# One kernel, one change: spare rows zeroed once instead of behind the tokens, and routing tables computed with the tiles on the partitions

## The chip, the cores and the metric

The kernel runs on one core of a Trainium2 chip. The metric is the device time in microseconds of one execution. The kernel before takes 1585.46 us, the median of three runs (1585.33 to 1586.87). The profile comes from one further execution of 1589.83 us.

## The reference, cut to what matters

Two decoder layers over x of 16 sequences x 100 rows x 256, with a context of 361 rows per sequence. After every part the input is added and a layer norm (no scale) follows.

```python
x = norm(x + causal_self_attention(x))           # 16 heads of 16, rotary projections
x = norm(x + cross_attention(x, ctx))            # 361 keys per sequence
x = norm(x + experts_0(x))                       # 8 experts, 256 -> 1024 -> 256, relu(g) * u
x = norm(x + gated_recurrence(x))
x = norm(x + cross_attention(x, ctx, mask))
x = norm(x + experts_1(x))                       # 16 experts, 256 -> 256 -> 256, norm and gelu

def experts(x):                                  # both: the two best experts of each token
    p = softmax(x @ Wr + br)
    w, e = top_k(p, 2)
    w = w / sum(w)                               # experts_0 adds eps, experts_1 clips the sum
    return sum(w[k] * expert[e[k]](x) for k in (0, 1))
```

Each expert works row by row, so that what stands in the unused rows of a tile touches no result.

## The kernel before, in words

The stages follow each other, with a barrier of all engines between them: self-attention (`sa`), cross-attention 0 (`xa0`), experts 0 (`ff0`), recurrence (`rec`), cross-attention 1 (`xa1`), experts 1 (`ff1`) and the last combine (`fin`). Within a stage each engine has its own written order; `pipeline` runs a `body` once per sequence `i`, some bodies ahead and some behind, the middle ones in a hardware loop (in the self-attention the first loop body is `i` = 4 and the last is 11). Semaphores tie the engines together.

Tokens reach their experts through a table of rows in DRAM, `xs`: every one of 16 experts has room for `CAP` = 1728 rows of 256 floats (1 KB), and behind them stand 128 spare rows (`SPARE`), which the self-attention clears from a zeroed tile (L304). In a cross-attention GpSimd writes each finished sequence into `xs` with two indirect DMAs (L1108), by the slots that VectorE worked out. The expert stage then reads whole tiles of 128 rows. Before, the 128 rows behind the last token of each expert were filled with zeros once the counts were known: `tails` (L1509 to L1517) works out where, and `fill_tails` (L1492 to L1498) on SyncE, ScalarE and GpSimd loads each position into a register and issues one copy of the 128 spare rows per expert, 8 in the first cross-attention and 16 in the second. SyncE waits for all of them at the end of the stage (L1502), behind the wait for the scatters (L1040).

Which tile belongs to which expert, and at which row it starts, is worked out by VectorE in `tile_rows` (L1519 to L1553), after the last sequence. There are 32 tiles in the first expert stage and 40 in the second, and the comparison of every tile with every expert lies in the free dimension of one partition: 256 or 640 elements per instruction. The results are three rows of integers on partition 0 (`r.expert`, `r.row`, `r.end`), which the engines of the next stage load into registers.

In the self-attention SyncE's body `i` does, in this order: the load of `x` for sequence `i` + 4 (L272), after GpSimd's `xb` of body `i`; the store of the result of sequence `i` - 2 (L289); at `i` = 3 a wait for the first two stores (L292) and two loads for the next stage (L659); at `i` = 0 the weights of the next stage (L170), the context, and the clearing of the spare rows (L304). All of these DMAs go through SyncE's one queue. TensorE's body `i` turns `x` of sequence `i` + 2 (L424), after its load has landed; VectorE's body `i` writes the normed rows of sequence `i` - 2 (L608) once the store of `i` - 4 has landed.

Of the kernel before, what the change touches and what calls it, by code (L numbers as in the profile page):

```python
# [179 lines left out]
def self_attention(nc, dram, x_in, x_out, xs, bd, lead):  # L180
# [68 lines left out]
    cleared, fb_in, fb_hi_done, fb_lo_done, fb_out = (st.sem(n) for n in ("cleared", "fb_in", "fb_hi", "fb_lo", "fb_out"))  # L249
    xs_spare = xs[SPARE:].rearrange("(r k) d -> r k d", r=ZERO_ROWS)  # L250

    with st.block() as block:
        @block.sync
        def _(sp):
# [5 lines left out]
            def body(at):  # L260
# [52 lines left out]
            sp.wait_ge(cleared, 16)  # L313
# [351 lines left out]
class Lead(Stage):  # L665
# [157 lines left out]
    def project_queries(self, pe, at, wr=None):  # L823
# [95 lines left out]
def cross_attention(nc, name, lead, x_out, routes, xs, dram, following=None):  # L919
# [59 lines left out]
    tables = TileTables(st, routes, iota, ones, pT[0][0:1, :, :, :].rearrange("p h c n -> p (h c n)"))  # L979
# [23 lines left out]
    with st.block() as block:  # L1003
        @block.sync
        def _(sp):
            for t, n in ((wr, f"{routes.name}_wr"), (br, f"{routes.name}_br"), (rank_in, "before"), (iota, "iota")):
                sp.dma_start(t.ap(), dram[n]).then_inc(s["r_in"], 16)
# [28 lines left out]
            tables.fill_tails(sp, xs, 0)  # L1036
# [4 lines left out]
            tables.wait_filled(sp)  # L1041

        @block.gpsimd
        def _(pool):
# [29 lines left out]
            def body(at):  # L1074
# [26 lines left out]
                if isinstance(i, int) and i == -1:  # L1101
                    pool.wait_ge(s["r_in"], 64)
# [7 lines left out]
            tables.fill_tails(pool, xs, 2)  # L1110

        @block.tensor
        def _(pe):
# [127 lines left out]
            tables.count(pe, ps_o[0:ROWS, 0:E])  # L1241

        @block.scalar
        def _(act):
# [44 lines left out]
            tables.fill_tails(act, xs, 1)  # L1289

        @block.vector
        def _(dve):
# [81 lines left out]
            def route(p, at):  # L1374
# [20 lines left out]
                if p == 3 and isinstance(i, int) and i == SEQS + 2:  # L1395
                    tables.tails(dve, ps_o[0:ROWS, 0:E])
# [40 lines left out]
            tables.tile_rows(dve)  # L1437
# [5 lines left out]
class Routes:  # L1443


    def __init__(self, nc, stack, name, experts, tiles):
# [10 lines left out]
        self.end, self.tail = (sb(n, [P, experts], I32) for n in ("end", "tail"))  # L1457
# [4 lines left out]
class TileTables:  # L1462
# [4 lines left out]
    SHARE = 3, 2, 3  # L1467

    def __init__(self, st, routes, iota, ones, room):
        self.routes, self.iota, self.ones = routes, iota, ones  # L1470
# [3 lines left out]
        self.one = sb("one", [1, E])  # L1474
        self.nt, self.nt2 = sb("nt", [ROWS, E], I32), sb("nt2", [ROWS, E], I32)
        self.tot, self.endf, self.begin, self.tailf = (sb(n, [1, E]) for n in ("tot", "endf", "begin", "tailf"))
        self.past, self.inside, self.at = (room[:, n * T * E:(n + 1) * T * E].rearrange("p (t e) -> p t e", t=T) for n in range(3))
        self.i128, self.ef, self.ef2, self.base, self.live, self.spare, self.row = (room[:, 3 * T * E + n * T:3 * T * E + (n + 1) * T] for n in range(7))
        self.one_set, self.counted, self.tails_done, self.step, self.done = (st.sem(f"tb_{n}") for n in ("one", "counted", "tails", "step", "done"))
        self.filled = [st.sem(f"tb_filled{k}") for k in range(3)]  # L1480
# [7 lines left out]
    def part(self, n):  # L1488
        unit = self.routes.experts // 8
        return range(unit * sum(self.SHARE[:n]), unit * sum(self.SHARE[:n + 1]))  # L1490

    def fill_tails(self, eng, xs, n):  # L1492

        E = self.routes.experts
        eng.wait_ge(self.tails_done, 1)
        for e in self.part(n):
            row = eng.value_load(self.routes.tail[0:1, e:e + 1], min_val=0, max_val=E * CAP - P)
            eng.dma_start(xs[bass.ds(row, P), :].rearrange("(a r) d -> a (r d)", a=16), xs[SPARE:SPARE + P, :].rearrange("(a r) d -> a (r d)", a=16)).then_inc(self.filled[n], 16)  # L1498

    def wait_filled(self, eng):  # L1500
        for n in range(3):
            eng.wait_ge(self.filled[n], 16 * len(self.part(n)))  # L1502

    def then(self, dve, ins):
        self.steps += 1
        ins.then_inc(self.step, 1)
        dve.wait_ge(self.step, self.steps)

    def tails(self, dve, ps):  # L1509

        E, r = self.routes.experts, self.routes
        self.steps = 0
        dve.wait_ge(self.counted, 1)
        dve.tensor_copy(self.tot[:, :], ps[0:1, :])
        self.then(dve, dve.tensor_scalar(self.nt[:, :], ps, float(P - 1), None, ALU.add))
        self.then(dve, dve.tensor_tensor(self.tailf[:, :], r.room[0:1, :], self.tot[:, :], ALU.add))
        dve.tensor_copy(r.tail[0:1, :], self.tailf[:, :]).then_inc(self.tails_done, 1)  # L1517

    def tile_rows(self, dve):  # L1519

        E, T, r = self.routes.experts, self.routes.tiles, self.routes

        def by_tile(a):
            return a.unsqueeze(1).to_broadcast([1, T, E])

        def by_expert(a):
            return a.unsqueeze(2).to_broadcast([1, T, E])

        def then(ins):
            self.then(dve, ins)  # L1530

        dve.wait_ge(self.one_set, 1)
        one = self.iota[0:1, :]
# [6 lines left out]
        then(dve.tensor_tensor(self.begin[:, :], self.endf[:, :], r.ntf[0:1, :], ALU.subtract))  # L1540
        dve.tensor_tensor(self.inside, by_tile(self.begin[:, :]), by_expert(one[:, 0:T]), ALU.is_le)
        dve.tensor_reduce(self.ef, self.past, AX.X, ALU.add)
        then(dve.scalar_tensor_tensor(self.tot[:, :], self.begin[:, :], -float(P), r.room[0:1, :], ALU.mult, ALU.add))
        dve.tensor_tensor(self.at, by_tile(self.tot[:, :]), by_expert(self.i128), ALU.add)
        dve.tensor_scalar(self.ef2, self.ef, float(E - 1), None, ALU.min)
        then(dve.tensor_tensor(self.inside, self.inside, self.past, ALU.subtract))
        dve.tensor_copy(r.expert[0:1, :], self.ef2)
        dve.tensor_reduce(self.live, self.inside, AX.X, ALU.add)
        then(dve.tensor_tensor(self.at, self.inside, self.at, ALU.mult))
        dve.tensor_scalar(self.spare, self.live, -float(SPARE), float(SPARE), ALU.mult, ALU.add)  # L1550
        then(dve.tensor_reduce(self.base, self.at, AX.X, ALU.add))
# [1115 lines left out]
```

## Time and profile before

| | us |
|---|---|
| median of 3 runs | 1585.46 |
| the profiled execution | 1589.83 |
| its span, first to last instruction | 1588.2 |
| TensorE busy, share of the span | 83% |
| VectorE busy | 61% |
| GpSimd busy | 52% |
| ScalarE busy | 38% |

Busy shares are averages over seven unlike stages. The page also cuts the span into 40 slices of 39.7 us each and gives, for each slice, TensorE's busy tenths, the granted clock, and what the DMA engines moved. The slices of the self-attention, the first five or six, read 110, 39, 23, 18, 31 and 151 GB/s; the mean over the whole span is 120 GB/s. All times below are microseconds from the start of the span. A sequencer's own instructions are marked with a q (SPq, POOLq); those of GpSimd's indirect DMAs count as work of the engine.

### The profile page before, as it was taken

How to read it: one execution, taken by the hardware profiler on the slowest of the kernel's cores; microseconds unless marked ns; L12 is line 12 of the kernel's file. 1: busy time of each engine (PE TensorE's matmuls, PEld its weight loads, DVE VectorE, ACT ScalarE, POOL GpSimd, SP SyncE). 2: the span in 40 equal slices, each digit the busy share in tenths (PEclk: the TensorE clock that was granted, in tenths of full speed). 3: DMA queues.
4: the chain of work that ended last, by engine and by line, in shares of the span. 5: the costliest groups of instructions: out<-in, count | busy, mean ns of one | idle time of the engine just before them, and what ended most of it. 6: DMA issues, size and time to landing. Idle time of an engine off the chain costs nothing. (4 is left out here: it accounts for less than half of the span.)

```text
span 1588.2 us, 37438 instructions
## 1 busy us (share of the span) xinstructions
PE 1312.2 (83%) x11474; PEld 1110.4 (70%) x11475; DVE 967.5 (61%) x3120; ACT 608.0 (38%) x1397; POOL 830.1 (52%) x860
## 2 busy tenths in 40 slices
PE   7999969999988289999999588699989994589920
PEld 6888848888877168787888587589888893356610
DVE  2777745777766554333444388567879884345536
ACT  1444425555444122222222298254444441134310
POOL 1522447777754346666650378576767743112256
PEclk7999989999998589999999799899999996689965
DMA  3100156666672531242100232576666642822223
GB/s 110 39 23 18 31 151 185 178 182 178 168 205 62 199 148 36 106 157 108 36 26 24 81 103 68 145 206 185 184 168 177 170 103 82 343 72 76 76 83 103
DMA packets 123559, 190.31 MB, mean 120 GB/s; under 512 B 36718, under 2 KB 108062, under 8 KB 120862
## 3 DMA queue, kind: packets, MB, share of 16 engines
q1 hardware_dynamic: 102306, 105.55, 23.3%
q10 hardware_dynamic: 11632, 46.74, 10.4%
q0 software_dynamic: 9488, 36.35, 6.7%
q8 instruction: 71, 1.16, 0.3%
q14 instruction: 62, 0.51, 0.1%
HBM read 133.88 MB, written 57.80 MB: 121 GB/s over the span
## 5 line engine op out<-in xcount | busy, mean ns | idle before, releaser
L1261 ACT ACTIVATE xa_m_pT<-xa_m_ps_t 121x400 f32<-121x400 f32 (+1 forms) x384 | 180.7, 504 | 196.5 <-PE xa_m_ps_t L1142 192.1
L1142 PE MATMUL xa_m_ps_t<-xa_qs,xa_ks 112*121 112x200 f32 (+1 forms) x768 | 158.1, 312 | 11.1 <-POOL xa_qs L1070 9.1
L1123 PE MATMUL xa_m_ps_s<-xa_ks,xa_qs 96*100 96x362 f32 x512 | 137.2, 350 | 33.6 <-PEq L155 21.2
L1070 POOL TENSOR_TENSOR xa_qs<-xa_m_nzT,xa_w_pick 16x800 fp32r<-16x800 f32 x64 | 98.7, 1543 | 103.5 <-ACT xa_m_nzT L1249 67.8
L1142 PEld LDWEIGHTS xa_m_ps_t<-xa_qs,xa_ks 112*121 112x121 f32 (+1 forms) x768 | 129.9, 191 | 23.3 <-issue 7.9
L1303 DVE TENSOR_REDUCE xa_m_nmx<-xa_m_ps_s 100x2 f32<-100x722 f32 x128 | 115.0, 905 | 49.3 <-PE xa_m_ps_s L1123 47.7
L1311 DVE CUSTOM_DVE_ANT_0 xa_m_junk<-xa_m_ps_s,xa_mb 100x361 bf16<-100x361 f32 x256 | 125.4, 530 | 11.8 <-issue 11.7
L1885 DVE TENSOR_TENSOR ff_h<-ff_ps_u,ff_rg 128x512 f32<-128x512 f32 x64 | 44.3, 692 | 119.9 <-PE ff_ps_u L1803 77.5
L1833 PE MATMUL ff_ps_y<-w_split,ff_hT_hi 128*128 x256 | 99.3, 420 | 7.0 <-DVE ff_hT_lo L1889 5.2
L1108 POOL DMA_INDIRECT xs<-xa_m_xo,r_slot x64 | 65.8, 1028 | 74.1 <-DVE r_slot L1406 64.3
L2364 POOL TENSOR_TENSOR ff_rstd<-ff_ve,ff_minus_half 128x1 f32<-128x1 f32 x40 | 30.6, 766 | 130.7 <-DVE ff_ve L2467 130.7
L1123 PEld LDWEIGHTS xa_m_ps_s<-xa_ks,xa_qs 96*100 96x100 f32 x512 | 73.5, 171 | 36.1 <-issue 34.7
L1858 ACT ACTIVATE ff_hT_hi<-ff_ps_h 128x512 fp32r<-128x512 f32 x64 | 38.4, 599 | 145.4 <-PE ff_ps_h L1812 145.4
L1803 PE MATMUL ff_ps_g<-w_split,ff_xT_hi 128*128 x256 | 85.4, 415 | 5.1 <-POOL w_split L1705 3.9
L1803 PE MATMUL ff_ps_u<-w_split,ff_xT_hi 128*128 x256 | 82.8, 405 | 0.0
L1853 ACT ACTIVATE ff_rg<-ff_ps_g 128x512 f32<-128x512 f32 x64 | 38.3, 598 | 103.5 <-PE ff_ps_g L1803 103.5
L1210 PE MATMUL xa_m_ps_o<-xa_m_pT,xa_va 121*32 121x100 f32 (+1 forms) x3072 | 75.7, 255 | 0.4 <-DVE xa_m_y L1339 0.3
L345 POOL TENSOR_TENSOR sa_rot<-sa_pc,sa_psn 128x300 f32<-128x300 f32 x16 | 13.1, 822 | 113.4 <-DVE sa_psn L613 113.4
L1834 PE MATMUL ff_ps_y<-w_split,ff_hT_lo 128*128 x256 | 72.4, 283 | 0.0
L1140 PE MATMUL xa_m_ps_t<-xa_m_mbT,xa_m_maskid 121*121 121x400 bf16 (+1 forms) x192 | 66.9, 348 | 5.4 <-POOL xa_qs L1070 3.6
L1210 PEld LDWEIGHTS xa_m_ps_o<-xa_m_pT,xa_va 121*32 121x32 f32 (+1 forms) x3072 | 68.6, 112 | 3.7 <-issue 0.7
L1833 PEld LDWEIGHTS ff_ps_y<-w_split,ff_hT_hi 128*128 128x128 f32 x256 | 48.6, 190 | 25.5 <-issue 16.9
(336 smaller groups left out, 3832.6 us busy)
## 6 DMA issues: line engine op xcount, KB each, us to landing
xa_ks<-kd ACTq DMA_DIRECT2D x180, 181.0 KB, 3.6
kd<-xa_kp SPq DMA_DIRECT2D x64, 362.0 KB, 3.6
w_raw<-in_ff_w POOLq DMA_DIRECT2D x4, 3072.0 KB, 10.7
xa_ctx<-in_ctxT SPq DMA_DIRECT2D x32, 361.0 KB, 4.5
xa_qs<-qd SPq DMA_DIRECT2D x192, 50.0 KB, 2.1
ff_x<-xs SPq DMA_DIRECT2D x72, 128.0 KB, 2.0
w_first<-in_ff_w POOLq DMA_DIRECT2D x3, 3072.0 KB, 10.4
ys<-ff_y SPq DMA_DIRECT2D x72, 128.0 KB, 1.7
```

The costliest lines, as they stand in the source:

```text
L1070: pool.tensor_tensor(qs[k][rows, h, :, :, :].rearrange("p r g n -> p (r g) n"), nzT[h][rows, :].unsqueeze(1).to_broadcast([ONES, 8, ROWS]) ...
L1108: pool.indirect_dma_start(xs, bass.IndirectOffsetOnAxis(ap=routes.slot[:, k, i - 3:i - 2], axis=0), xo[at.slot(-3)][:, :], None).then_inc( ...
L1123: done = pe.matmul(ps_s[0:ROWS, 2 * (p % 2) + r, 0:KEYS_EVEN], qs[at.slot(1)][0:PACK, p // 4, r, p % 4, :], ks[k][0:PACK, p, :], start=Tru ...
L1140: pe.matmul(bank, maskid[0:kn, 0:kn], mbT[k][0:kn, c, :].unsqueeze(1).to_broadcast([kn, 4, ROWS]), start=True, stop=False)
L1142: done = pe.matmul(ps_t[0:kn, u % 2, g * 2 * ROWS:(g + 1) * 2 * ROWS], ks[k][0:PACK + ONES, 2 * t + g, k0:k0 + kn], qs[at.slot(0)][0:PACK ...
L1210: done = pe.matmul(ps_o[g * VW:(g + 1) * VW, j * ROWS:(j + 1) * ROWS], va[prv][0:kn, k, h, :], pT[prv][0:kn, h, k, :], start=k == 0, stop= ...
L1261: act.activation(pT[at.slot(0, 2)][0:kn, 4 * t:4 * t + 4, c, :], ps_t[0:kn, u % 2, 0:QUAD].rearrange("p (h n) -> p h n", h=4), ACT.Exp).th ...
L1303: dve.tensor_reduce(nmx[k][:, 2 * p:2 * p + 2], ps_s[0:ROWS, 2 * (p % 2):2 * (p % 2) + 2, 0:KEYS], AX.X, ALU.max, negate=True).then_inc(s[ ...
L1311: done = dve.tensor_tensor_reduce(junk[:, 2 * (p % 2) + r, :], ps_s[0:ROWS, 2 * (p % 2) + r, 0:KEYS], mb[k][:, :], -1.0, -2.0 * MASKED, AL ...
L1803: done = pe.matmul(bank[:, :], xT[nx][par][:, c, :], gu[:, at, nw, m, c, k * HALF:(k + 1) * HALF], start=c == 0 and nx == nw, stop=c == KC ...
L1833: pe.matmul(ps_y[:, :].rearrange("p (n d) -> p n d", n=2), hT[0][:, q, :], down[:, at_post, :, q, :], start=q == 0, stop=False)
L1834: done = pe.matmul(ps_y[:, 0:D], hT[1][:, q, :], down[:, at_post, 0, q, :], start=False, stop=q == FC - 1)
```

## The change: what it does

In the self-attention, SyncE clears all the room of the 16 experts, 1728 rows each, by copies in DRAM. Each copy's source is the first 64 spare rows, named 27 times by a step of 0; three experts are cleared in body 1, three in body 2, two in body 3, and one in each of the eight loop bodies. The copies stand behind the store of their body, and the first ones wait for the spare rows to be cleared. The end of the stage waits for all 16. `tails`, `fill_tails` and `wait_filled` are gone from both cross-attentions.

The tables are computed with one tile per partition (32 or 40) and one expert per element (8 or 16). The tile's number comes from a new input, `column`, which holds 0 to 127 down the partitions and is loaded as a fifth DMA at the start of each cross-attention. Two products with the identity on TensorE turn the two result columns into rows in PSUM, and VectorE copies these into the integer rows.

```diff
+    xs_expert = xs[0:SPARE].rearrange("(e b c r) d -> e b c (r d)", e=E1, c=8, r=8)
+    xs_zeros = xs[SPARE:SPARE + 64].rearrange("(c r) d -> c (r d)", r=8).unsqueeze(0).to_broadcast([CAP // 64, 8, 8 * D])
+    CLEAR = {1: range(0, 3), 2: range(3, 6), 3: range(6, 8)}
...
                     sp.dma_start(xs_spare, zeros[:, :].unsqueeze(1).to_broadcast([ZERO_ROWS, P // ZERO_ROWS, D])).then_inc(cleared, 16)
+                if isinstance(i, int) and i in CLEAR:
+                    sp.wait_ge(cleared, 16)
+                    for e in CLEAR[i]:
+                        sp.dma_start(xs_expert[e], xs_zeros).then_inc(cleared_rows, 16)
+                if not isinstance(i, int):
+                    sp.dma_start(xs_expert[i + 4], xs_zeros).then_inc(cleared_rows, 16)
...
-            sp.wait_ge(cleared, 16)
+            sp.wait_ge(cleared_rows, 16 * E1)
...
-            for t, n in ((wr, f"{routes.name}_wr"), (br, f"{routes.name}_br"), (rank_in, "before"), (iota, "iota")):
+            for t, n in ((wr, f"{routes.name}_wr"), (br, f"{routes.name}_br"), (rank_in, "before"), (iota, "iota"), (column, "column")):
...
-            tables.fill_tails(sp, xs, 0)
...
-            tables.wait_filled(sp)
...
-            tables.fill_tails(pool, xs, 2)
...
             tables.count(pe, ps_o[0:ROWS, 0:E])
+            tables.turn(pe, ps_o)
...
-            tables.fill_tails(act, xs, 1)
...
-                if p == 3 and isinstance(i, int) and i == SEQS + 2:
-                    tables.tails(dve, ps_o[0:ROWS, 0:E])
...
-            tables.tile_rows(dve)
+            tables.tile_rows(dve, ps_o)
...
+    def turn(self, pe, ps):
+        T = self.routes.tiles
+        pe.wait_ge(self.step, self.STEPS)
+        for n in range(2):
+            done = pe.matmul(ps[0:1, n * T:(n + 1) * T], self.col[:, n:n + 1], self.ident[0:T, 0:T], start=True, stop=True)
+        done.then_inc(self.turned, 1)
...
+        then(dve.tensor_scalar(self.nt[:, :], ps[0:ROWS, 0:E], float(P - 1), None, ALU.add))
         then(dve.tensor_scalar(self.nt2[:, :], self.nt[:, :], P.bit_length() - 1, None, ALU.logical_shift_right))
         then(dve.tensor_copy(r.ntf[:, :], self.nt2[:, :]))
+        then(dve.tensor_tensor_scan(endf, self.one[:, :], r.ntf[0:T, :], 0.0, ALU.mult, ALU.add))
+        dve.tensor_copy(r.end[0:1, :], self.endf[0:1, :])
+        dve.tensor_scalar(past, endf, tile, None, ALU.is_le)
+        then(dve.tensor_tensor(begin, endf, r.ntf[0:T, :], ALU.subtract))
+        dve.tensor_scalar(within, begin, tile, None, ALU.is_le)
+        dve.tensor_reduce(col(2), past, AX.X, ALU.add)
+        then(dve.tensor_scalar(base, begin, tile, -float(P), ALU.subtract, ALU.mult))
+        dve.tensor_tensor(inside, within, past, ALU.subtract)
+        dve.tensor_scalar(col(1), col(2), float(E - 1), None, ALU.min)
+        then(dve.tensor_tensor(at, base, r.room[0:T, :], ALU.add))
+        dve.tensor_reduce(col(3), inside, AX.X, ALU.add)
+        then(dve.tensor_tensor(row, inside, at, ALU.mult))
+        dve.tensor_scalar(col(4), col(3), -float(SPARE), float(SPARE), ALU.mult, ALU.add)
+        then(dve.tensor_reduce(col(5), row, AX.X, ALU.add))
+        then(dve.tensor_tensor(col(0), col(5), col(4), ALU.add))
+        dve.wait_ge(self.turned, 1)
+        dve.tensor_copy(r.row[0:1, :], ps[0:1, 0:T])
+        dve.tensor_copy(r.expert[0:1, :], ps[0:1, T:2 * T]).then_inc(self.done, 1)
```

Here `then` adds a semaphore increment and a wait of VectorE for it; `past`, `begin`, `base` and the rest are 32 x 8 or 40 x 16 pieces of one reused tile.

## Rows read from the trace of the kernel before

**Rows 1.** Windows, self-attention: start:end, us, then busy (instructions) of each engine, PEclk, DMA share, GB/s.

```profile
100.00:110.00 10.00, 9.91 (x131) 8.62 (x130) 8.39 (x21) 4.47 (x12) 2.81 (x4) 1.00 0.06 16
```

**Rows 2.** Timeline of TensorE, self-attention: start us, us busy, engine, line, operation.

```profile
86.60 0.39 PE L424 MATMUL sa_ps_p<-sa_ident,sa_x 100*128 100x100 f32 x2
97.81 0.39 PE L424 MATMUL sa_ps_p<-sa_ident,sa_x 100*128 100x100 f32 x2
```

**Rows 3.** Timeline of SyncE's DMA issues in the self-attention.

```profile
39.02 0.63 SPq L304 DMA_DIRECT2D xs<-sa_zeros  x1
42.32 15.23 SPq L272 DMA_DIRECT2D sa_x<-in_x  x2
59.54 0.30 SPq L289 DMA_DIRECT2D x<-sa_xo  x1
70.82 0.29 SPq L272 DMA_DIRECT2D sa_x<-in_x  x1
71.15 0.34 SPq L289 DMA_DIRECT2D x<-sa_xo  x1
```

**Rows 4.** Waits of SyncE's queue, 60 to 130 us: us in total, times, longest.

```profile
SPq L292 <- DMA x<-sa_xo: 1.9, 1, 1.9
```

**Rows 5.** Windows around one load and one store of 100 rows in the self-attention.

```profile
42.00:44.00 2.00, 2.00 (x20) 2.00 (x19) 1.07 (x4) 1.63 (x4) 0.29 (x1) 1.00 0.21 65
...
94.00:94.40 0.40, 0.40 (x8) 0.40 (x6) 0.40 (x1) 0.09 (x1) 0.00 (x0) 1.00 0.43 102
94.40:94.80 0.40, 0.40 (x5) 0.35 (x4) 0.40 (x2) 0.40 (x2) 0.00 (x0) 1.00 0.63 195
```

**Rows 6.** Windows while weights load in ff0, then while the fills of xa1 run.

```profile
556.00:558.00 2.00, 2.00 (x6) 1.59 (x5) 2.00 (x1) 0.60 (x1) 2.00 (x1) 0.50 1.00 426
...
1346.00:1347.00 1.00, 0.00 (x0) 0.00 (x0) 0.96 (x3) 0.00 (x0) 0.49 (x1) 0.50 0.97 336
1347.00:1348.00 1.00, 0.00 (x0) 0.00 (x0) 0.25 (x2) 0.00 (x0) 0.00 (x0) 0.50 0.83 336
```

**Rows 7.** Windows around TensorE's pause between ff0 and rec (PEclk is third from last).

```profile
892.00:894.00 2.00, 0.00 (x0) 0.00 (x0) 0.17 (x1) 0.20 (x1) 0.10 (x1) 0.68 0.00 0
...
908.00:910.00 2.00, 2.00 (x12) 2.00 (x12) 0.00 (x0) 1.41 (x2) 1.70 (x2) 0.55 0.94 261
```

**Rows 8.** Timeline of TensorE: the same products at the low and at the full clock.

```profile
7.77 4.96 PE L469 MATMUL sa_ps_p<-sa_xT,sa_w 128*128 128x100 f32 x24 [0.43 <-ACT sa_xT L515]
...
35.53 2.89 PE L469 MATMUL sa_ps_p<-sa_xT,sa_w 128*128 128x100 f32 x24 [0.26 <-DVE sa_va L601]
```

**Rows 9.** Ends of both cross-attentions (L1003): duration ns min/median/max, first and last start us.

```profile
L1003 POOLq DRAIN  x2: 5041/5088/5134, 532.7 to 1346.3; - x2
...
L1003 SPq DRAIN  x2: 7/7/7, 536.6 to 1350.3; - x2
```

**Rows 10.** Timeline, ends of xa0 and xa1.

```profile
527.50 0.15 DVE L1514 COPY xa_m_tb_tot<-xa_m_ps_o 1x8 f32<-1x8 f32 x1 [0.48 <-PE xa_m_ps_o L1486]
...
528.43 0.17 DVE L1404 TENSOR_REDUCE xa_m_slotf<-xa_m_pk 100x2 f32<-100x16 f32 x1
528.63 0.17 DVE L1406 CAST r_slot<-xa_m_slotf 100x2 int32<-100x2 f32 x1
528.71 0.17 DVE L1534 TENSOR_SCALAR xa_m_tb_nt<-xa_m_tb_nt 100x8 int32<-100x8 int32 x1
...
530.39 0.98 POOL L1108 DMA_INDIRECT xs<-xa_m_xo,r_slot  x1 [0.31 <-issue]
...
533.29 0.17 DVE L1553 CAST r_row<-xa_m_pT 1x32 int32<-1x32 f32 x1
...
1340.93 0.99 POOL L1108 DMA_INDIRECT xs<-xa_m_xo,r_slot  x1 [0.30 <-issue]
...
1347.11 0.17 DVE L1553 CAST r_row<-xa_m_pT 1x40 int32<-1x40 f32 x1
```

**Rows 11.** All 64 scatters (L1108): time from issue to landing.

```profile
DMA to landing us min/median/max: 2.7/3.6/5.0
```

More of the change, by code:

```diff
@@ L833, in project_queries @@
             if isinstance(i, int) and i == 2:
-                pe.wait_ge(s["r_in"], 64)
+                pe.wait_ge(s["r_in"], 80)
             for c in range(KC):
@@ L977, in cross_attention @@
         beat = st.sb("beat", [ROWS, 2])
-    tables = TileTables(st, routes, iota, ones, pT[0][0:1, :, :, :].rearrange("p h c n -> p (h c n)"))
+    column = st.sb("column", [P, 1])
+    tables = TileTables(st, routes, column, ones, ident, pT[0][:, :, :, :].rearrange("p h c n -> p (h c n)"))
     ps_s = st.ps("ps_s", [P, 4, BANK])
@@ L1456, in __init__ @@
         self.row = sb("row", [P, tiles], I32)
-        self.end, self.tail = (sb(n, [P, experts], I32) for n in ("end", "tail"))
+        self.end = sb("end", [P, experts], I32)
         self.room = sb("room", [P, experts], F32)
@@ L1462, with __init__ @@
 class TileTables:
-    SHARE = 3, 2, 3
-    def __init__(self, st, routes, iota, ones, room):
-        self.routes, self.iota, self.ones = routes, iota, ones
+    def __init__(self, st, routes, column, ones, ident, room):
+        self.routes, self.column, self.ones, self.ident = routes, column, ones, ident
         E, T = routes.experts, routes.tiles
@@ L1473, in sb @@
             return st.sb(f"tb_{n}", shape, dt)
-        self.one = sb("one", [1, E])
+        self.one = sb("one", [T, E])
         self.nt, self.nt2 = sb("nt", [ROWS, E], I32), sb("nt2", [ROWS, E], I32)
[L1476 to L1480, printed above, removed]
+        self.endf, self.begin, self.base, self.past, self.inside, self.within, self.at, self.row = (room[0:T, n * E:(n + 1) * E] for n in range(8))
+        self.col = room[0:T, 8 * E:8 * E + 8]
+        self.one_set, self.counted, self.step, self.turned, self.done = (st.sem(f"tb_{n}") for n in ("one", "counted", "step", "turned", "done"))
     def prepare(self, pool):
@@ L1486, in count @@
         pe.matmul(ps, self.ones[:, :], self.routes.so_far[SEQS % 2][:, :], start=True, stop=True).then_inc(self.counted, 1)
[L1488 to L1512, printed above, removed]
-        dve.wait_ge(self.counted, 1)
[L1514 to L1533, printed above, removed]
+    def turn(self, pe, ps):
[4 more added lines that the diff above has]
+        done.then_inc(self.turned, 1)
@@ new lines, with tile_rows, then, col @@
+    STEPS = 10
+    def tile_rows(self, dve, ps):
+        E, T, r = self.routes.experts, self.routes.tiles, self.routes
+        steps = [0]
+        def then(ins):
+            steps[0] += 1
+            ins.then_inc(self.step, 1)
+            dve.wait_ge(self.step, steps[0])
+        endf, begin, base, past, inside, within, at, row = (t[:, :] for t in (self.endf, self.begin, self.base, self.past, self.inside, self.within, self.at, self.row))
+        def col(n):
+            return self.col[:, n:n + 1]
+        tile = self.column[0:T, 0:1]
+        dve.wait_ge(self.one_set, 1)
+        dve.wait_ge(self.counted, 1)
+        then(dve.tensor_scalar(self.nt[:, :], ps[0:ROWS, 0:E], float(P - 1), None, ALU.add))
@@ L1540, in tile_rows @@
[L1540 to L1551, printed above, removed]
-        then(dve.tensor_tensor(self.row, self.base, self.spare, ALU.add))
@@ L1553, in tile_rows @@
-        dve.tensor_copy(r.row[0:1, :], self.row).then_inc(self.done, 1)
+        then(dve.tensor_tensor_scan(endf, self.one[:, :], r.ntf[0:T, :], 0.0, ALU.mult, ALU.add))
[5 more added lines that the diff above has]
+        then(dve.tensor_scalar(base, begin, tile, -float(P), ALU.subtract, ALU.mult))
@@ L2638, in layout @@
     t["before"] = np.triu(np.ones((ROWS, ROWS), f32), 1)
+    t["column"] = np.arange(P, dtype=f32)[:, None]
     t["iota"] = np.broadcast_to(np.arange(P, dtype=f32)[None, :], (P, P))
```

10 lines of the change are left out of this document (3 added, 7 removed).

## The prediction

> **What bounds the kernel now.** I read the page's 40 slices first, then windows and timelines of the stages that the diff touches, then the ends of both cross-attentions. In the self-attention the reader is to see that TensorE has no room: 9.91 us busy of 10, at the full clock, with the DMA engines at 0.06 [rows 1]. Its period is 11.2 us per sequence: the transposes of x7 and x8 (I number x, copies c1 to c16 and stores s from the diff's order, x and s from 0) start at 86.60 and 97.81 [rows 2]. These are the first work that needs a load of SyncE, so they are the deadlines of x7 and x8. The loads are issued well ahead: x7 at 70.82 for 86.60 [rows 2, 3]. At the ends of the cross-attentions nothing computes for long; what ends last is GpSimd's drain, 5.1 us from 532.7 to 537.8 and 5.0 us from 1346.3 to 1351.4, with SyncE ready at 536.6 and 1350.3 [rows 9] and VectorE's tables at 533.5 and 1347.3 [rows 10]. Whatever shortens these ends shortens the kernel one for one, as does whatever delays TensorE in the self-attention.
>
> **Ends of the stages, the gain.** The last GpSimd DMA of before is a fill, the last of after is the second scatter, issued at 530.39 and 1340.93 [rows 10]. VectorE no longer waits 0.48 us for the count ahead of the slots (row of 527.50, four instructions of 0.15 us with it); the positions that it then adds come from ScalarE shortly behind the same moment, so I take 0.36 us of this as gained. The last scatter is then over at 530.39 + 0.98 - 0.36 = 531.0 and 1341.5. What follows it has two prices. By the drain of before, which starts beside a DMA of 0.5 us and lasts 4.6 us past it [rows 9], the stage ends at 535.6 and 1346.1 instead of 537.8 and 1351.4: 2.2 + 5.3 = 7.5 us gained. By SyncE's wait, with a median landing of 3.6 us [rows 11] and the 0.6 us that SyncE takes from a landing to its drain, it ends at 530.03 + 3.6 + 0.6 = 534.2 and 1344.8: 3.5 + 6.6 = 10.1 us, if the drain behind an indirect DMA is shorter. No row shows that drain, so these are the two ends; the DMA just ahead of the drain is the nearer likeness, and I take 8.0 us.
>
> **The tables** are then not last. New are 18 VectorE instructions on at most 16 elements per partition: ten with a wait for themselves, one 0.20 us behind the other, and eight at 0.08 us (528.43, 528.63, 528.71 [rows 10]), together 2.6 us. The two products cost TensorE 0.39 us at the full clock [rows 2], some 0.7 us at the low one (4.96 against 2.89 us for one group [rows 8]), two handovers of 0.1 us included in 0.9; two copies 0.3. From 528.4 that ends at 532.2, and at 1342.8 in the second, 2.0 us before SyncE. A doubled TensorE part would still be covered. Nothing but the end of the stage is queued behind the new waits of TensorE and VectorE. The fifth small load at the start of a cross-attention holds SyncE 0.4 us; its first store of queries is 0.4 us later and the loads behind it wait longer than that for GpSimd's keys anyway: 0, and 0.8 us if that cover fails in both.
>
> **The copies, the cost.** One expert is 1728 KB = 1.77 MB, the sixteen 28.3 MB, all through SyncE's queue, ahead of later loads. What counts is S, the time of one copy. First, how many engines it runs on. A store of 100 rows moves at a DMA share of 0.63, that is 10 of 16 engines [rows 5], not 16: ten is the largest number up to 16 that divides 100. The copy's outermost count is the 27 repetitions of its source; dealt out like the 100 rows it runs on nine engines. Second, what an engine moves: while the fills run, 336 GB/s at shares of 0.97 and 0.83, on the mean 23.3 GB/s per busy engine; weights into SBUF 26.6 [rows 6]. Nine engines at 26.6 give S = 7.4 us, at the 21.6 of the slower fill window 9.1 us. I take 24.6, between the two means: S = 8.0 us.
>
> The Trainium skill, "DMA: Bandwidth & Descriptors", section "Rules for kernel authors", speaks against this change: an outermost dimension below 16, such as a leading zero-stride broadcast, confines the whole DMA to at most that many engines; its section on why a DMA increments its semaphore by 16 gives the largest divisor up to 16 of both sides' slowest dimensions. By that rule 27 gives nine; the ten engines of the 100-row store agree with it, and no row shows a copy whose outer count is 27.
>
> Now the queue. The spare rows are cleared by a DMA issued at 39.02, and the engines go quiet within 42 to 44 (share 0.21) [rows 3, 5]; c1 is issued at about 43.8. Bytes move 0.9 us behind an issue (the store of 93.3, two periods behind that of 71.15 [rows 3], moves from the window of 94.0 [rows 5]): 44.7. c1 to c3 end at 44.7 + 3S = 68.7; x6, issued at 57.25 (the second of the pair whose row starts at 42.32 [rows 3]), is needed at 75.4: in time. c4 to c6 are issued at 60, ahead of x7. A transfer of 100 KB takes 0.5 us (195 GB/s [rows 5]), and a landing follows the last byte by 0.7 us (store 1: issued at 71.15, 0.34 long, then 1.9 us of wait [rows 3, 4]). x7 lands at 44.7 + 6S + 1.5 + 0.7 = 94.9, 8.3 us late; TensorE stands.
>
> Store 1 lands 0.5 us later, and SyncE's body 3 waits for it (L292). Behind that wait are queued the two loads for the next stage, c7, c8, and x8 of body 4. So c7 starts at 47.4 + 6S + 0.8 (issues) + 0.9 + 1.0 (the two loads' data) = 50.1 + 6S, and x8 lands at 50.1 + 8S + 1.2 = 115.3, for a deadline of 97.8: 17.5 us late, which contains the first 8.3. From there each loop body adds one copy, 8.0 us and 1.0 us of x and store, to a period of 11.2: x9 lands at about 125.2, needed at 109.0 + 19.6 = 128.6. The queue catches up; no further stall.
>
> A pause also costs clock. TensorE's last product before the recurrence ends at 889.3; the granted clock falls within 892 to 894 from 2.4 to 1.2 GHz and comes back only within 908 to 910 (first and last of nine windows of 2 us; the seven between are at 0.50, with TensorE busy again from 904.5) [rows 7]. Five busy microseconds at the low clock, where 2.89 us of work take 4.96 [rows 8], lose 2.1 us. The first pause's loss is swallowed by the wait for x8, the second's is not: 17.5 + 2.1 = 19.6 us.
>
> **Sum.** The profiled execution took 1589.83 us around its span of 1588.2: + 19.6 - 8.0 = + 11.6, so 1601.4 us. The runs' median of 1585.46 lies 4.4 below it: 1597.1 us. This case's own range: S = 7.4 with the gain of 10.1 gives + 4.7, S = 9.1 with 7.5 gives + 20.9, and 0.8 for the small load: 1590 to 1607.
>
> **Rivals.**
>
> *The copies run on all the engines* (the other side: faster). If the 27 x 64 KB are dealt out as 216 or more pieces over 16 engines, as the fills' sixteen pieces are (share 0.97 [rows 6]), S = 1.77 MB / (16 x 23.3 to 24.6 GB/s) = 4.5 to 4.7 us. x8 would land at 51.3 + 8S = 88.5, before 97.8: no stall, only the 8.0 us of the ends: 1577.5 us (1575.4 with the full 10.1). It decides from S below 51.3 + 8S = 97.8, S = 5.8 us, so twelve engines are nearly enough. For it: the fills' rate. Against it: the ten engines of 100 rows.
>
> *The copies are slower than any row* because all engines read the same 64 KB at the same moment, as the fills' sixteen different pieces did not. Or the engines' instruction fetches, which share the DMA engines, come late behind 64 KB pieces. At S = 12, x8 is 49.5 us late and, as 13 us per body exceed 11.2, seven more x add 1.8 each: + 49.5 + 12.6 - 8.0 = + 54, 1640 us. It decides from S = 10.2. Nothing speaks for it but that no row shows such a source; the fills reached 336 GB/s from one 128 KB.
>
> *The ends don't shorten*: the drain behind the scatter lasts as long as landing and fills together did. Then + 19.6 alone: 1605 us. Against it: the drain began beside the last DMA in both stages, 814 us apart, with the same length.
>
> **How the numbers follow.** A measurement of this kernel tells 0.2%, 3.2 us, from no change. The forecast has 0.65, full engines 0.20, slow copies 0.09, ends that don't shorten 0.06. The forecast's lower edge touches the band of no change with 0.03 and full engines reach it with 0.02, where the copies still stall a little. Faster 0.18, same 0.05, slower 0.62 + 0.09 + 0.06 = 0.77. The range runs from 1576, which leaves out a third of the full-engine case, to 1610, which leaves out the slow copies; the likeliest case alone spans 1590 to 1607.
>
> **What would show it.** In the profile of after: SyncE's queue with copies on xs in DRAM in bodies 1 to 3 and eight more 11 us apart; windows from 45 to 115 with a DMA share near 0.56 (9 of 16), not 1.0; TensorE waiting for sa_x at L424 twice, 8 us near 87 and about 7 us near 109, and PEclk at 0.5 behind each; SyncE's wait at L292 at 23 us instead of 1.9. At the ends, no L1498, GpSimd's drain behind L1108, VectorE's last instruction 3.8 us behind the slots. The forecast is wrong if the share in those windows is above 0.75, if L424 waits for nothing, or if the drains keep their distance to the next stage.

## The result, and the profile after

The kernel after takes 1591.4 us in the median (1585.2 to 1600.2, 20 runs), the kernel before 1584.9 us (1578.4 to 1588.6, 20 runs). The ratio is 1.0049 with a 95% interval of 1.0033 to 1.0064: 5.2 to 10.1 us slower (the medians differ by 6.5, the ratio says 7.8), for a forecast of + 11.6. The profiled execution of after has a span of 1595.9 us, 7.7 above that of before.

The self-attention first. The timeline of the kernel after (start, us busy, engine, line, operation; in brackets the idle time before it and what ended it), SyncE's queue and TensorE's transposes of x7 and x8 together:

```profile
42.41 2.45 SPq L312 DMA_DIRECT2D xs<-xs  x3
55.21 0.31 SPq L276 DMA_DIRECT2D sa_x<-in_x  x1
57.47 0.31 SPq L293 DMA_DIRECT2D x<-sa_xo  x1
57.82 2.31 SPq L312 DMA_DIRECT2D xs<-xs  x3
68.74 0.30 SPq L276 DMA_DIRECT2D sa_x<-in_x  x1
69.09 0.34 SPq L293 DMA_DIRECT2D x<-sa_xo  x1
...
93.09 0.60 PE L434 MATMUL sa_ps_p<-sa_ident,sa_x 100*128 100x100 f32 x2 [8.49 <-DMA sa_x<-in_x]
93.48 3.62 PE L446 MATMUL sa_ps_p<-sa_rot,sa_w 128*128 128x100 f32 x16
...
93.52 0.67 SPq L669 DMA_DIRECT2D xa_x<-x  x2
94.23 1.55 SPq L312 DMA_DIRECT2D xs<-xs  x2
96.16 0.32 SPq L276 DMA_DIRECT2D sa_x<-in_x  x1
...
113.64 0.59 PE L434 MATMUL sa_ps_p<-sa_ident,sa_x 100*128 100x100 f32 x2 [7.43 <-DMA sa_x<-in_x]
...
119.89 2.89 PE L479 MATMUL sa_ps_p<-sa_xT,sa_w 128*128 128x100 f32 x24
```

These are the rows that had 86.60 and 97.81 and no bracket in before [rows 2]. Six copies have been issued ahead of x7 when it is issued at 68.74, and x7 is used at 93.09. SyncE then stands in front of x8, which is issued only at 96.16 and used at 113.64. SyncE's own wait that was 1.9 us [rows 4], in the waits of its queue:

```profile
SPq L296 <- DMA x<-sa_xo: 24.0, 1, 24.0
```

Windows of the kernel after (start:end, us, then busy and instructions of PE, PEld, DVE, ACT, POOL, then PEclk, DMA share, GB/s):

```profile
45.00:50.00 5.00, 5.00 (x67) 4.35 (x65) 3.57 (x9) 2.20 (x5) 1.39 (x2) 1.00 0.55 236
50.00:60.00 10.00, 9.91 (x115) 8.94 (x108) 7.69 (x17) 5.33 (x13) 4.99 (x12) 1.00 0.56 234
...
86.00:88.00 2.00, 0.00 (x0) 0.00 (x0) 0.00 (x0) 0.00 (x0) 0.00 (x0) 0.69 0.60 262
88.00:90.00 2.00, 0.00 (x0) 0.00 (x0) 0.00 (x0) 0.00 (x0) 0.00 (x0) 0.50 0.28 109
...
98.00:100.00 2.00, 1.91 (x16) 1.56 (x14) 1.69 (x5) 1.63 (x5) 0.00 (x0) 1.00 0.72 305
...
114.00:116.00 2.00, 2.00 (x12) 2.00 (x10) 0.00 (x0) 1.19 (x3) 0.00 (x0) 0.50 0.61 262
```

The share of 0.56 is nine engines of sixteen. (A packet counts in the window in which it starts, so short windows scatter, some even above a share of 1.) In the pauses every engine is idle, the granted clock falls from 2.4 to 1.2 GHz, and the first work behind each runs at the low one (16 products of L446 in 3.62 us; the same group in before, at 98.04, 1.95).

Now the ends. Instructions of the cross-attention's block line (L1014; duration in ns min/median/max, first and last start), and the last stretch of both ends in the timeline of after:

```profile
L1014 POOLq DRAIN  x2: 5582/5594/5605, 548.3 to 1355.7; - x2
L1014 SPq DRAIN  x2: 7/7/7, 552.9 to 1360.2; - x2
L1014 SPq EVENT_SEMAPHORE  x2: 17/17/17, 554.1 to 1361.4; - x2
```

```profile
548.13 0.17 DVE L1412 CAST r_slot<-xa_m_slotf 100x2 int32<-100x2 f32 x1
...
549.89 0.99 POOL L1117 DMA_INDIRECT xs<-xa_m_xo,r_slot  x1 [0.30 <-issue]
...
551.08 0.37 PE L1494 MATMUL xa_m_ps_o<-xa_w_ident,xa_m_pT 32*1 32x32 f32 x4 [3.72 <-DVE xa_m_pT L1532]
551.55 0.18 DVE L1534 CAST r_row<-xa_m_ps_o 1x32 int32<-1x32 f32 x1 [0.53 <-PE xa_m_ps_o L1494]
551.66 0.17 DVE L1535 CAST r_expert<-xa_m_ps_o 1x32 int32<-1x32 f32 x1
...
1355.47 0.17 DVE L1412 CAST r_slot<-xa_m_slotf 100x2 int32<-100x2 f32 x1
...
1357.23 1.01 POOL L1117 DMA_INDIRECT xs<-xa_m_xo,r_slot  x1 [0.30 <-issue]
...
1359.14 0.18 DVE L1535 CAST r_expert<-xa_m_ps_o 1x40 int32<-1x40 f32 x1
```

The clean measure of an end is from the last cast of the slots, the last thing that both kernels have, to SyncE's release into the next stage: 554.1 - 548.13 = 6.0 and 1361.4 - 1355.47 = 5.9 us in after. Before, the cast of 528.63 [rows 10] and these rows, of its timeline and its block line, give 538.0 - 528.63 = 9.4 and 1351.5 - 1339.17 = 12.3:

```profile
1339.17 0.17 DVE L1406 CAST r_slot<-xa_m_slotf 100x2 int32<-100x2 f32 x1
```

```profile
L1003 SPq EVENT_SEMAPHORE  x2: 17/17/17, 538.0 to 1351.5; - x2
```

So the ends gave 3.4 + 6.4 = 9.8 us. GpSimd's drain is still last (549.89 + 0.99, then until 553.9: 3.0 us behind the scatter; 3.1 in the second), SyncE is 1.0 us ahead of it, VectorE's tables 2 us.

The stall is measured as cleanly by SyncE's stores (x<-sa_xo), from the first to the sixth: 59.54 to 115.71 before, 57.47 to 133.37 after, so 75.9 instead of 56.2: + 19.7 us. The first is in the rows of before [rows 3] and in the timeline of after, the sixth here, before and after:

```profile
115.71 0.30 SPq L289 DMA_DIRECT2D x<-sa_xo  x1
```

```profile
133.37 0.31 SPq L293 DMA_DIRECT2D x<-sa_xo  x1
```

Sum: 19.7 - 9.8 = + 9.9, inside the interval of the times. The stages of the two profiled executions say 7.4: self-attention + 20.7 (the first store is 2.1 us earlier, and 3.0 us more come in behind the sixth store; what these are I did not test), the two cross-attentions - 4.6 and - 4.4, the other stages together - 4.3. What these last 4.3 are is the first thing to test.

### The profile page after: what moved, and what is told of

Read it like the earlier page. It is cut to its first block and busy times, and to the rows that moved or that the text cites. A ratio compares the mean times of both kernels' runs of the same rounds, so it can differ in the third digit from the quotient of the medians.

```text
span 1595.9 us, 37334 instructions
## 1 busy us (share of the span) xinstructions
PE 1313.3 (82%) x11482; PEld 1111.8 (70%) x11483; DVE 962.2 (60%) x3112; ACT 607.3 (38%) x1397; POOL 826.1 (52%) x851
## 3 DMA queue, kind: packets, MB, share of 16 engines
q10 hardware_dynamic: 11440, 45.96, 10.2%
```

## The experiments

Three numbers are read from each profile: the stall (first to sixth store, less the 56.17 of before), and the two ends. "Sum" is stall less the shortening of the ends (from 9.4 and 12.3). Times against the kernel before on the same chip, in us of 1585, 95% interval in brackets.

| kernel | stall | ends | sum | measured |
|---|---|---|---|---|
| before, again | 0.0 | 9.4, 12.5 | 0 | (one profile) |
| after | 19.7 | 6.0, 5.9 | + 9.9 | + 7.8 (5.2 to 10.1) |
| short clear | 0.0 | 6.0, 5.9 | - 9.8 | - 15.9 (12.2 to 19.5) |
| copies only | 20.1 | 9.4, 12.6 | + 20 | + 17.8 (13.3 to 22.0) |
| 16 x 4 KB pieces | 26.2 | 6.1, 5.9 | + 16.4 | + 13.6 (8.4 to 18.7) |
| one copy per body | 0.0 + 4.3 | 6.0, 5.9 | - 5.5 | - 9.7 (6.7 to 12.8) |
| 16 x 54 KB pieces | 4.5 | 6.0, 6.0 | - 5.3 | - 14.9 (10.5 to 19.2) |
| GpSimd's queue | 22.1 | 6.0, 5.9 | + 12.3 | + 8.7 (5.2 to 12.0) |
| old tables | 19.3 | 6.0, 8.3 | + 11.9 | + 7.6 (4.8 to 10.6) |
| 16 x 54 KB, spread | 0.0 | 6.0, 5.9 | - 9.8 | - 10.0 (6.7 to 13.3) |
| 12 engines | 2.3 | 6.0, 6.0 | - 7.5 | - 10.1 (6.3 to 13.9) |
| 8 engines | 26.3 | 6.0, 5.9 | + 16.5 | + 20.6 (16.6 to 24.6) |

In five kernels the sum lies outside the interval of the times (short clear, one copy per body, 16 x 54 KB pieces, GpSimd's queue, old tables), and with eight engines at its edge: the two pieces of the sum are not all that differs.

### The two halves apart

Only the first 640 rows of each expert cleared, in pieces of 4 KB on sixteen engines:

```diff
-    xs_expert = xs[0:SPARE].rearrange("(e b c r) d -> e b c (r d)", e=E1, c=8, r=8)
+    xs_expert = xs[0:SPARE].rearrange("(e n) d -> e n d", e=E1)[:, 0:640, :].rearrange("e (a b r) d -> e a b (r d)", a=16, r=4)
```

> The kernel after, but only rows 0 to 639 of each expert's 1728 are zeroed (the rest is left out), with an outermost count of 16: 10.5 MB instead of 28.3. It shows what the ends of the cross-attentions give without the stall. Theory: the self-attention takes its 224.6 us of before (+0 to +1), the two cross-attentions lose 4.6 and 4.4 us as in the kernel after, and the shorter pause of TensorE gives clock back in both feed-forwards (3.1 and 2.3 us as in the kernel after): -14 us, 1571 us. Rival: the 5.4 us of the feed-forwards are chance of one execution and have nothing to do with the ends: only -9, 1576 us.

Measured 1571.0 us (1568.7 to 1574.1, 6 runs), ratio 0.990. No wait for sa_x behind the first load, self-attention 224.4 us, ends 6.0 and 5.9. The time fits the theory but its reason does not: the feed-forwards took 353.7 and 168.9 us, 0.7 and 3.9 below before, not 3.1 and 2.3, and the cross-attentions 2.8 and 10.2 below, not 4.6 and 4.4.

The kernel before with the copies and nothing else:

> The kernel before with nothing but the sixteen copies added, fills and tables as before. Theory: self-attention +20.7 us as in the kernel after, every later stage as before (cross-attention 313.4 and 332.1, feed-forward 354.4 and 172.8): 1605.6 us. Rival, by which the gain in the feed-forwards comes from later starts and not from shorter pauses: they shorten by 5.4 here too, 1600 us. Rival, by which the copies cost what was predicted: +19.6, 1604.5, not told apart from the first by the time, but by the stall: two waits for sa_x of 8.5 and 6.9 us.

Measured 1604.4 us (1598.6 to 1607.4, 6 runs), ratio 1.0112. The stall is there in full (20.1 us, waits of 8.7 and 7.4 us), with the old fills and tables. And the feed-forwards took 353.7 and 169.3 us although the ends are those of before: the second is 3.5 us shorter without any shorter pause ahead of it. My theory that the ends give clock back falls. The kernel before once more:

> The kernel before, unchanged, profiled once more, to see how much of a stage's difference is chance of one execution. Theory (chance): feed-forwards come out near 353.7 and 169.3 us as in the kernel with nothing but copies added, so 1 to 4 us below the first profile of before (354.4 and 172.8), and the second cross-attention 2 to 3 below 332.1. Rival (the changed kernels do gain in the feed-forwards): 354.4 and 172.8 again within 0.5.

One execution of 1588.0 us. The feed-forwards took 350.8 and 173.3 us, the second cross-attention 333.7. So the first differs by 3.6 us between two executions of one kernel, more than the 3.1 between after and before; over all profiles here it lies between 350.4 and 354.4, the second between 168.9 and 173.3, whatever the kernel. The 4.3 us outside the stall and the ends are of the size of this chance. The second did not come out at 169.3 as the theory of chance had it, nor the second cross-attention below 332.1, so these two are less well explained. Of the second feed-forward: both profiles with the old kernel have 173, but so does the kernel with 54 KB pieces (172.8), which has the new ends.

### What sets the length of the stall: backlog of bytes, by engines and pieces

> The kernel after, with each copy dealt out as 16 x 27 pieces of 4 KB instead of 27 x 8 of 8 KB: the same bytes, outermost count 16. Theory (the stall comes from nine engines, 26 GB/s each): S = 1.77 MB / (16 x 26) = 4.3 us, DMA share near 1.0 while copies run, x8 lands at 51.3 + 8S = 85.4, ahead of 97.8: no wait of TensorE, self-attention 224.6 to 227 us, whole -12 to -14: 1571 to 1573 us. Rival (what an engine moves between two places of DRAM is bounded by the DRAM, or by 4 KB pieces): S stays above 5.8 us, the stall stays in part, 1580 or more.

The edit: dst `"(e a b r) d -> e a b (r d)", a=16, r=4`, source 16 x 27 repetitions of 4 rows. Measured 1597.6 us (1593.6 to 1610.8, 7 runs), ratio 1.0086, stall 26.2 us. My theory failed: sixteen engines were slower than nine. The window of 45 to 80 us of this kernel, then of the one with large pieces below (columns as above):

```profile
45.00:80.00 35.00, 34.63 (x432) 30.52 (x431) 27.69 (x66) 17.10 (x43) 21.79 (x25) 1.00 1.00 206
```

```profile
45.00:80.00 35.00, 34.63 (x432) 30.56 (x431) 27.61 (x66) 17.34 (x43) 21.56 (x25) 1.00 0.94 301
...
45.00:50.00 5.00, 4.91 (x43) 4.54 (x42) 3.59 (x7) 3.02 (x8) 0.00 (x0) 1.00 1.19 420
```

All engines are busy and move 206 GB/s, 13 each, where the 64 KB pieces of after move 26 each. Was it the pieces, or a limit from DRAM to DRAM?

```diff
+    xs_expert = xs[0:SPARE].rearrange("(e a b r) d -> e a b (r d)", e=E1, a=16, r=54)
+    xs_zeros = xs[SPARE:SPARE + 54].rearrange("(a b r) d -> a b (r d)", a=1, b=1).to_broadcast([16, 2, 54 * D])
```

> The kernel after with each copy dealt out as 16 x 2 pieces of 54 KB, one zeroed source of 54 rows for all. Packets of the copies in after are of 64 KB, 2.4 us each on nine engines (27 GB/s per engine); the 4 KB pieces on sixteen engines moved 13 GB/s each. Theory (the small pieces made sixteen engines slow): 16 x 26 GB/s, S = 4.2 us, DMA 350 to 420 GB/s, no wait for sa_x, 1572 us. Rival (from DRAM to DRAM the chip moves some 240 GB/s however many engines work): 210 to 250 GB/s at a share near 1.0, S = 7.2, the two waits of 8.5 and 7 us are back, 1590 to 1595 us.

Measured 1570.8 us (1567.3 to 1578.9, 4 runs), ratio 0.9906. There is no wait for sa_x behind the first load, and 301 GB/s between 45 and 80 instead of 206: the rival's 240 GB/s is no limit, and small pieces were the larger part of the loss (the two kernels also differ in what they read, sixteen pieces of 4 KB or one of 54 KB, which wasn't tried apart). But the rate per engine of the theory failed. 301 GB/s at a share of 0.94 are 20 GB/s per engine, not 26, so S was about 5.5 us (1.77 MB at 16 x 20 GB/s), not 4.2. The first window's 420 stands beside a share of 1.19 and comes to 22 per engine. Sixteen engines are here no faster than twelve (below), and the kernel stays just under the turning point of 5.8 us.

In the profiled execution 4.5 us of stall stay, of another kind. It is the slowest of this kernel's four (1578.9 us, the others 1567.3 to 1573.6), so the others may not have it. The timeline of its TensorE:

```profile
97.69 0.39 PE L434 MATMUL sa_ps_p<-sa_ident,sa_x 100*128 100x100 f32 x2
97.92 1.73 PE L446 MATMUL sa_ps_p<-sa_rot,sa_w 128*128 128x100 f32 x14
101.99 0.64 PE L446 MATMUL sa_ps_p<-sa_rot,sa_w 128*128 128x100 f32 x2 [2.35 <-issue]
```

It stops after 14 of 16 products of one group, with its inputs there and nothing that released it ("issue"), while the DMA engines are at 0.93 (90 to 100 us). Two kernels put the forecast's formula (x8 lands 8 S behind a fixed start) to a test, with 12 x 3 pieces of 48 KB and 8 x 4 of 54 KB:

> The kernel after, bursts in the same bodies, each copy as 12 x 3 pieces of 48 KB. Theory (the outermost count gives the engines, each moves 27 GB/s, and the point of decision is S = 5.8): DMA share 0.75 and 310 to 325 GB/s between 45 and 80, S = 5.6 us, x8 lands about 95 for a deadline of 96 to 98: no wait for sa_x above 2 us, self-attention 225 to 231 us, 1571 to 1579. Rival (the backlog counts more than by this sum, as the kernel with GpSimd's queue shows): one wait of 5 us or more, 235 and over.

> The kernel after, bursts in the same bodies, each copy as 8 x 4 pieces of 54 KB. Theory: DMA share 0.50 to 0.53 and 213 to 220 GB/s, S = 8.3 us against 7.5 in after. The first wait for sa_x grows by 6 x 0.8 = 4.8 us to 13, the end of the second moves by 8 x 0.8 = 6.4 us: self-attention about 251.5 us, 1598 us. Rival (a burst costs once, whatever the engines): 245 us as in after, 1591.

Twelve engines: 1573.4 us (1572.0 to 1576.7, 4 runs), ratio 0.9936; 324 GB/s at a share of 0.76 in the first copies, one wait of 2.2 us where none above 2 was expected, stall 2.3. Eight: 1601.9 us (1596.1 to 1605.0, 5 runs), ratio 1.0130; share 0.51, 210 GB/s, waits of 12.9 and 8.1, stall 26.3, 6.6 more than in after where 6.4 were expected; the whole self-attention took 247.6 us, 3.9 less than expected. Windows of 45 to 80 of the two:

```profile
45.00:80.00 35.00, 34.72 (x435) 30.87 (x435) 27.32 (x66) 17.27 (x42) 22.64 (x26) 1.00 0.70 283
```

```profile
45.00:80.00 35.00, 34.72 (x435) 30.81 (x434) 27.64 (x66) 16.73 (x42) 22.64 (x26) 1.00 0.51 210
```

### Where the copies stand

One nine-engine copy per body:

```diff
-    CLEAR = {1: range(0, 3), 2: range(3, 6), 3: range(6, 8)}
+    CLEAR = {1: (0,), 2: (1,), 3: (2,), 12: (11, 12), 13: (13,), 14: (14,), 15: (15,)}
-                    sp.dma_start(xs_expert[i + 4], xs_zeros).then_inc(cleared_rows, 16)
+                    sp.dma_start(xs_expert[i - 1], xs_zeros).then_inc(cleared_rows, 16)
```

> The kernel after, nine engines per copy as there, but one copy per body: bodies 1 to 15, two in body 12. Theory (the stall comes from what stands ahead of the loads in SyncE's queue): a copy of 7.4 us per period of 11.2 us leaves the queue empty each time, no wait of TensorE for sa_x; bodies 13 to 15 have the next stage's loads behind copies, 0 to 4 us there: self-attention 225 to 229, whole 1571 to 1576 us. Rival (the copies slow the loads and stores by sharing engines wherever they stand): TensorE waits for sa_x again, +10 or more over that.

Measured 1576.7 us (1573.3 to 1581.1, 9 runs), ratio 0.9939. The same bytes on the same nine engines stall nothing, since each copy is over before the next is asked for. The last store alone is late: it follows SyncE's loads of queries (L917), which wait 5.5 us for a store that stands behind a copy, and from the fifteenth to the last store it takes 9.1 us for 4.7, the 4.3 of the table. The self-attention ends at 230.8 for 224.6, where 225 to 229 were expected.

The same bursts, issued by GpSimd:

> The kernel after, with the same bursts of the same copies on nine engines, issued by GpSimd instead of SyncE, in the same bodies. Theory (x7 and x8 wait because they stand behind the copies in one queue, not because engines are busy): no wait of TensorE for sa_x, self-attention 224.6 to 228 us, 1572 to 1577 us. Rival (engines busy with 64 KB pieces delay whatever comes, in any queue): x loads of 100 KB take 2.4 us or more longer each, but only a burst's length counts; if the loads are served last, the stall of 15 us stays, 1590.

Measured 1593.1 us (1588.5 to 1596.4, 6 runs), ratio 1.0055, stall 22.1 us. The theory that another queue would spare the loads fails. Two other things come out too. A window of this kernel, its timeline, and what its two queues moved from 64 to 67 us (q0 is GpSimd's, q1 SyncE's; packets, MB, share of 16 engines) and SyncE's from 97 to 100:

```profile
50.00:60.00 10.00, 9.91 (x135) 9.00 (x134) 7.57 (x20) 4.76 (x12) 7.67 (x15) 1.00 0.95 317
```

```profile
58.02 0.29 SPq L276 DMA_DIRECT2D sa_x<-in_x  x1
58.53 0.38 SPq L293 DMA_DIRECT2D x<-sa_xo  x1
...
85.34 0.56 PE L434 MATMUL sa_ps_p<-sa_ident,sa_x 100*128 100x100 f32 x2 [10.88 <-DMA sa_x<-in_x]
...
101.00 0.41 DVE L618 TENSOR_SCALAR sa_xo<-sa_y,sa_mv,sa_rstd 100x256 f32<-100x256 f32 x1 [6.81 <-DMA x<-sa_xo]
```

```profile
q0 software_dynamic: 27, 1.05, 90.1%
q1 hardware_dynamic: 20, 0.02, 1.9%
...
q1 hardware_dynamic: 197, 0.18, 18.2%
```

First, the copies did not keep to nine engines: the same 27 x 64 KB run at a share of 0.95 and 317 GB/s. So this kernel changes the engines as well as the queue; a copy takes 5.6 us in place of 7.5. Second, the load that TensorE waits for at 85.34 is x6, issued at 58.02 when only three copies had been issued, and 27 us on its way; in after x6 was in time (transposed at 73.32). The store of 58.53 keeps VectorE waiting until 101.0, and with it the transposing of x7, TensorE's next pause.

So it isn't only the bytes that stand ahead of a load. A load is 100 rows of 1 KB, ten on each of ten engines. From 64 to 67 us SyncE's queue moves 20 such rows beside 1.05 MB of GpSimd's in pieces of 64 KB; from 97 to 100, with GpSimd's copies at their end, it moves nearly 200. At one or two rows per engine in 3 us, ten rows take 15 to 30 us. The two queues take turns on an engine, a small row for a large piece, and copies issued after the load are moved in between: from 50 to 85 us GpSimd's queue moved 10.5 MB, six copies, three of them issued behind x6. The Trainium skill, "DMA: Bandwidth & Descriptors", section "Issuing engines are not separate DMA queues", says that DMAs started by different engines run on the same sixteen and interleave; this trace agrees, with 20 rows between 1.05 MB of copies.

Large pieces, and none behind body 13 (`CLEAR = {1: (0, 1, 2), 2: (3, 4), 3: (5,), 12: (14,), 13: (15,)}`, loop bodies `i + 2`):

> The kernel after with pieces of 54 KB on sixteen engines and the copies spread: three, two and one in bodies 1 to 3, one per loop body, one each in bodies 12 and 13, so that none stands in bodies 14 and 15. In the kernel with large pieces in bursts TensorE stood 4 us at 98 to 102, where nothing that the profile shows released it and every engine was idle (the entry of the loop, with the DMA engines at 0.9 to 1.0); with one nine-engine copy per body the stage ended 6.2 us late, with SyncE's loads of the last bodies behind copies. Theory: both are gone, self-attention 224.6 to 226 us; with 9.8 us from the ends 1570 to 1575 us. Rival (that pause at 98 to 102 has nothing to do with the DMA load): it is there again, 229 us, 1575 to 1579.

Measured 1573.3 us (1568.2 to 1575.2, 6 runs), ratio 0.9937 (0.9916 to 0.9958); its profile has a span of 1566.4. Neither the pause at 98 to 102 nor the late last store is there; but this profile is of the fastest of its six executions (1568.2 us), as that with the pause was of the slowest of four, so that the spreading took away the pause is not shown. The kernel computes all that after does and is faster than before and after. So are those with large pieces in bursts, with twelve engines, and with one copy per body; these four can't be told apart by their times.

### What the new tables are worth

The kernel after with the tables of before (`tails` and `tile_rows` on one partition, `fill_tails` gone):

> The kernel after with the tables as before (on one partition, tails computed but no fills), so fills gone and copies made. From the last cast of the slots to the end of the stage before took 9.4 and 12.3 us, after 6.0 and 5.9. VectorE's old tables end 4.8 and 8.1 us behind that cast. Theory: the first cross-attention's end is GpSimd's drain behind the scatter, 6.0 us as in after; the second's is VectorE's tables, 8.1 + 0.5 = 8.6 us: 2.7 us slower than the kernel after, 1594 us. Rival, by which the tables are never last: 6.0 in both, 1591 us.

Measured 1593.2 us (1587.2 to 1596.2, 9 runs), ratio 1.0048. Its block line (L1012):

```profile
L1012 POOLq DRAIN  x2: 5585/5588/5591, 541.2 to 1343.7; - x2
L1012 DVEq DRAIN  x2: 207/208/209, 545.6 to 1351.4; - x2
...
L1012 SPq EVENT_SEMAPHORE  x2: 17/17/17, 546.9 to 1351.8; - x2
```

In the first cross-attention GpSimd's drain ends at 546.8 and is last, so the new tables bring nothing there. In the second VectorE is last: 8.3 us from the cast to the release, for 5.9. So 7.4 of the 9.8 us come from the fills that are gone, and 2.4 from the tables, once the fills are gone, all in the second cross-attention. 2.4 us are below what these runs' times can tell; only the profile shows them.

## Why the prediction was right or wrong, step by step

**Nine engines: right.** Share 0.55 to 0.58 for 0.56; issued by SyncE, the counts of 8, 12 and 16 gave 0.51, 0.76 and 1.00. That was the choice against the strongest rival. The Trainium skill, "DMA: Bandwidth & Descriptors", section "Rules for kernel authors", has the engines limited by the outermost dimension; all four counts agree.

**S = 8.0: nearly right as a sum, with a wrong part, and partly luck.** The rate was 26 GB/s per engine, not 24.6: 7.4 to 7.5 us per copy, as the weights' row had it, and with that alone the sum would have given some 15 us of stall. From the first copy's bytes, at 44.1, to x7 and x8, S comes out as 7.8 and 7.9. The nine engines don't end together: the share is down to 0.28 in the window of 88 to 90, one piece of 64 KB still starts at 89.7, and x7 waits for it until 93.09. The sum had no term for this; the low rate stood in for it.

**The two waits: right.** x7 came 8.5 us late for 8.3; SyncE stood at L296 for 24.0 us, for 23. The whole stage ran 2.0 us ahead of before (TensorE fell idle at 84.60, where before goes on with x7 at 86.60), so x8 was due at 95.8 and came 17.8 us late for 17.5: it landed 1.7 us sooner than the forecast had it and was due 2.0 sooner, and the two nearly cancel. **Clock: right.** From L434 to L479 it took 6.25 us after the second pause, 4.43 before: 1.8 for 2.1. **No further stall: right**, the stores are 11.2 us apart from 122.18 on. Sum 19.7 for 19.6.

**The rival of all engines and its turning point at S = 5.8: borne out within the lag of the slowest engine.** Twelve engines need 5.5 us per copy by their bytes, which the formula lets through; 2.3 us of stall came. The eight's 6.6 fit the slope of 8 S.

**The reason given for the waits was right for one queue.** The working puts x7 and x8 behind the copies "all through SyncE's queue". What SyncE's queue moved in after from 72 to 88 us, then from 88 to 93 (x7 and the second store, 200 rows of 1 KB, were issued by 69.4):

```profile
DMA packets 81, 4.02 MB, mean 251 GB/s; under 512 B 18, under 2 KB 18, under 8 KB 18
...
DMA packets 209, 0.32 MB, mean 63 GB/s; under 512 B 27, under 2 KB 207, under 8 KB 207
```

While the copies run not one row of 1 KB moves (the 18 small packets are under 512 B); behind them 180 move in 5 us. In one queue the rows stand behind the copies; from GpSimd's queue they take turns with them, and the stall is 22.1 us. A reader who drew from the forecast's reason the cure of another queue would have lost time, for this second mechanism, of which the forecast says nothing.

**The gain of the ends was mis-sized.** Taken were 8.0 us by the likeness of the direct DMA's drain of 4.6 us; the drain lasts 3.0 us behind a scatter, and the gain is 9.8, near the other end of the stated 7.5 to 10.1. VectorE's tables were right: their last cast ends 3.7 us behind the start of that of the slots, for 3.8, and is not last. The small load costs nothing that shows: the first store of queries is 0.5 us later, the loads behind it are not; it wasn't tried alone.

**The forecast's distance, + 11.6 for + 6.5.** 1.8 us are the ends. The rest, 3.4 us, is between the sum of the profile's pieces (+ 9.9) and the median, and the interval spans it. In ten of the eleven timed kernels the time lies below the sum, by 0.2 to 9.6 us (one lies 4 above), 3 in the mean of all; part of that may be real. One place to look is the second cross-attention. It took 320.3 to 327.7 us in the nine profiles with new tables and no fills, and 329.5 to 333.7 in the three with fills: 8.9 less in the mean, where its end gives 6.4. In the first cross-attention the means differ by 3.4, just its end. Whether the other 2.5 us belong to the change or to chance is open, since stages that the change doesn't touch differ by up to 4 us between executions.

## What to carry to other kernels

A background copy in the same queue costs what it leaves in the engines when the next urgent transfer is issued: compare copies in flight times their length with the slack of that transfer (here 8 S against 46 us), and read the length from engines (divisor of the outermost count) times what one engine moves with pieces of that size and with that many engines at work. Allow for the slowest engine. Spread such copies so that each is done before the next, keep them out of the bodies in which the next stage's loads begin, and make pieces large. Another queue was no remedy here: small rows then took turns with large pieces. Where two things end a stage together, as fills and tables here, measure from the last common instruction to the release, since whole stages differ by more than the gain from one execution to the next.

## What was not expected of the hardware

Between two places of DRAM, pieces of 48 to 64 KB moved at 25 to 27 GB/s per engine on eight, nine and twelve engines (210, 239 and 283 GB/s from 45 to 80 us), but at 20 on sixteen (301 GB/s at a share of 0.94); pieces of 4 KB moved 13 per engine on sixteen. A copy of 27 x 64 KB kept to nine engines from SyncE's queue (share 0.56), while a run of them from GpSimd's kept nearly all sixteen busy (0.95). With both queues at work, 3 us moved 20 rows of 1 KB for SyncE beside 1.05 MB for GpSimd. GpSimd's drain at the end of a block lasted 3.0 us past a scatter and 4.6 past a direct DMA. In one profiled execution a TensorE group stood still for 2.35 us in its middle with nothing to wait for that the profile shows; no row here tells why.
